# Time mix: side work of the scan steps laid out by a table of 64 steps, mixing on ScalarE and GpSimd

## The edit

- `extras` reads a table `TIMES` of 4 x 16 steps. A mix is now four items of one tile each. A product of four matmuls is two items of two matmuls, `k-` and `k`, both into the same bank, and so are the layer norm's and the low-rank products. The VectorE parts `lscale` and `lin` are two items of two tiles.
- The mixing was one VectorE instruction a tile, (bank + bias) x `sx`, and one GpSimd add of `xa` for two tiles. Now ScalarE adds the bias as it empties the bank, and GpSimd multiplies by `sx` and adds `xa`, one instruction each a tile. The mix banks come from ScalarE's ring.
- `w2` is loaded without the zero rows: the mix product uses 32 rows of it and of `lora`.
- The bonus vector is multiplied once into the matrix of the head sum (`bonus_sum`), and `k` x `r` moves from VectorE to GpSimd.
- GpSimd's splitting of `v` uses a tile of its own (`v_rest`) and not `std`.

```diff
@@ -81,7 +81,7 @@
     sb, ps, sem = st.sb, st.ps, st.sem
     W = sb("W", [P, 5, FT, D])
     w1 = sb("w1", [P, FT, MIX * DM])
-    w2 = sb("w2", [P, MIX, D])
+    w2 = sb("w2", [P, 2, D])
     d1 = sb("d1", [P, FT, DD])
     d2 = sb("d2", [P, D])
     vec = sb("vec", [P, len(RV), FT])
@@ -89,7 +89,7 @@
     prev = sb("prev", [P, B, 2, FT])
     mean_of = sb("mean_of", [P, P])
     head_mean = sb("head_mean", [P, P])
-    head_sum = sb("head_sum", [P, P])
+    bonus_sum = sb("bonus_sum", [P, FT, P])
     rep = sb("rep", [P, 4, P], BF16)
     sel = sb("sel", [P, 4, 32])
     eps_t = sb("eps", [P, 1])
@@ -103,6 +103,7 @@
     std = sb("std", [P, T])
     r, k, w = (sb(n, [P, 2, T]) for n in "rkw")
     v, g = sb("v", [P, T]), sb("g", [P, T])
+    v_rest = sb("v_rest", [P, T])
     v_part = sb("v_part", [P, 3, T], BF16)
     v_st = sb("v_st", [P, 2, 4, T], BF16)
     bonus = sb("bonus", [P, T])
@@ -136,27 +137,36 @@
     MIXES = "wvkrg"
     STREAM = {"k": 0, "w": 1, "v": 2, "r": 3, "g": 4}
     SLOT = {"r": 0, "k": 1, "v": 2, "g": 3}
-    LN = ["lmean", "lvar", "lrec0", "lrec1", "lscale", "sx", "lin", "lora"]
-    FRONT = LN + ["mixw", "mixv", "dec", "v", "mixk", "mixr", "mixg", "k", "r", "w"]
+    MIX_OF = {f: [f"mix{f}{t}" for t in range(FT)] for f in MIXES}
+    LN = ["lmean-", "lmean", "lvar-", "lvar", "lrec0", "lrec1", "lscale0", "lscale1", "sx", "lin0", "lin1",
+          "lora0-", "lora0", "lora1-", "lora1"]
+    FRONT = LN + MIX_OF["w"] + MIX_OF["v"] + ["dec-", "dec", "v-", "v"] + MIX_OF["k"] + MIX_OF["r"] + MIX_OF["g"] + [
+        "k-", "k", "r-", "r", "w"]
+    AFTER = ["k-", "k", "v-", "v", "r-", "r", "w"]
     GROUP_NORM = ["att", "gmean", "gvar", "grec0", "grec1", "gscale", "out0", "out1", "out2", "out3"]
-    DVE_USES = {"bonus": 1, "gmean": 1, "lmean": 1, **{f"out{i}": 1 for i in range(FT)}, **{"mix" + f: FT for f in MIXES}}
-    ACT_USES = {"gvar": 1, "lvar": 1, "lora": 2, "dec": 1, **{f: 1 for f in "kvrwg"}}
+    DVE_USES = {"bonus": 1, "gmean": 1, "lmean": 1, **{f"out{i}": 1 for i in range(FT)}}
+    ACT_USES = {"gvar": 1, "lvar": 1, "lora0": 1, "lora1": 1, "dec": 1, **{f: 1 for f in "kvrwg"},
+                **{name: 1 for f in MIXES for name in MIX_OF[f]}}
+    TIMES = [
+        [["r-"], ["r"], ["k-"], ["k", "att"], ["rku", "w"], ["gmean"], ["bonus", "v-"], ["v"],
+         ["gvar", "mixg0"], ["grec0", "mixg1", "mixg2"], ["grec1", "mixg3"], ["gscale"], ["g-"], ["g", "out0"],
+         ["out1", "out2"], ["out3"]],
+        [["lmean-"], ["lmean"], ["k-"], ["k", "att"], ["rku", "w", "lvar-"], ["lvar", "gmean"], ["bonus", "v-"], ["v"],
+         ["gvar", "r-"], ["r", "grec0"], ["grec1"], ["gscale", "g-"], ["g", "lrec0"], ["out0", "lrec1"],
+         ["out1", "out2", "lscale0"], ["out3", "lscale1"]],
+        [["r-", "sx"], ["r"], ["k-", "lin0"], ["k", "att", "lin1"], ["rku", "w"], ["gmean", "lora0-"],
+         ["lora0", "bonus"], ["v-"], ["v", "gvar"], ["lora1-", "grec0"], ["lora1", "grec1"], ["gscale", "g-"],
+         ["g", "mixw0"], ["out0", "mixw1", "mixw2"], ["out1", "out2", "mixw3"], ["out3", "mixv0", "mixv1"]],
+        [["mixv2", "mixv3"], ["mixk0", "mixk1"], ["mixk2", "mixk3"], ["att", "mixr0", "mixr1"],
+         ["rku", "mixr2", "mixr3"], ["gmean", "dec-"], ["dec", "bonus"], ["v-"], ["v", "gvar"], ["grec0", "k-"],
+         ["grec1", "k"], ["gscale", "g-"], ["g", "w"], ["out0", "r-"], ["r", "out1"], ["out2", "out3"]],
+    ]
 
     def extras(ft, j, first=False, last=False):
 
-        names = {2: ["rku"] if first else ["att", "rku"], 5: ["bonus"], 12: ["g"]}.get(j, [])
-        if not first:
-            names = names + {5: ["gmean"], 8: ["gvar"], 9: ["grec0"], 10: ["grec1"], 11: ["gscale"],
-                             13: ["out0", "out1"], 14: ["out2"], 15: ["out3"]}.get(j, [])
-        if ft < FT - 1:
-            names = names + {1: ["k"], 6: ["v"], 8: ["r"], 10: ["w"]}.get(j, [])
-        if not last:
-            names = names + {
-                1: {3: ["lmean"], 7: ["lvar"], 13: ["lrec0"], 14: ["lrec1"], 15: ["lscale"]},
-                2: {2: ["sx"], 4: ["lin"], 9: ["lora"]},
-                3: {1: ["mixw"], 3: ["mixv"], 6: ["dec"], 7: ["mixk"], 8: ["v"], 10: ["mixr"], 11: ["k"], 13: ["mixg"],
-                    14: ["r"], 15: ["w"]}}.get(ft, {}).get(j, [])
-        return names
+        dropped = GROUP_NORM * first + FRONT * (first or last) if ft in (0, FT - 1) else FRONT * last
+        kept = AFTER if ft < FT - 1 else []
+        return [name for name in TIMES[ft][j] if name not in dropped or name in kept]
 
     def count(uses, tiles, last=False):
 
@@ -186,6 +196,14 @@
     def after(b, ft):
         return (b, ft + 1) if ft + 1 < FT else (b + 1, 0)
 
+    def of(name, b, ft):
+
+        if name in GROUP_NORM:
+            return before(b, ft)
+        if name in AFTER:
+            return after(b, ft)
+        return ((b, 0) if ft == 0 else (b + 1, 0)) if name in FRONT else (b, ft)
+
     rep_f = streams["g"][:, 0, :].rearrange("p (j m) -> p j m", j=4)
 
     block = ctx.enter_context(nc.Block())
@@ -241,9 +262,13 @@
             pe.wait_ge(act_free, base[1] + max(n + 1, RING))
             return act_bank[n % RING]
 
-        def product(bank, weights, rows, m=P):
-
-            for kt in range(FT):
+        def product(name, take, weights, rows, m=P):
+
+            full = name[-1] != "-"
+            bank = opened.pop(name) if full else take()
+            if not full:
+                opened[name[:-1]] = bank
+            for kt in range(FT)[FT // 2:] if full else range(FT)[:FT // 2]:
                 mm = nc.tensor.matmul(bank[0:m, :], weights[:, kt], rows[:, kt], start=kt == 0, stop=kt == FT - 1)
             return mm
 
@@ -268,16 +293,21 @@
         def extra(name, b, ft):
 
             n = b * FT + ft
-            if name in SLOT:
-                pe.wait_ge(mixed, (b * MIX + MIXES.index(name) + 1) * 2)
-                product(act_take(), W[:, SLOT[name], :, ft * P:(ft + 1) * P], streams[name]).then_inc(act_full, 1)
+            if name[0] in SLOT and name[1:] in ("", "-"):
+                f = name[0]
+                if name[1:] == "-":
+                    pe.wait_ge(mixed, (b * MIX + MIXES.index(f) + 1) * FT)
+                mm = product(name, act_take, W[:, SLOT[f], :, ft * P:(ft + 1) * P], streams[f])
+                if name == f:
+                    mm.then_inc(act_full, 1)
             if name == "w":
                 pe.wait_ge(dec_done, b + 1)
                 nc.tensor.matmul(act_take()[:], d2[:, ft * P:(ft + 1) * P], dec[:], start=True, stop=True)\
                     .then_inc(act_full, 1)
             if name == "bonus":
                 pe.wait_ge(rku_done, n + 1)
-                nc.tensor.matmul(dve_take()[:], head_sum[:], bonus[:], start=True, stop=True).then_inc(dve_full, 1)
+                pe.wait_ge(summed, FT)
+                nc.tensor.matmul(dve_take()[:], bonus_sum[:, ft], bonus[:], start=True, stop=True).then_inc(dve_full, 1)
             if name == "gmean":
                 pe.wait_ge(att_done, n + 1 + 2)
                 nc.tensor.matmul(dve_take()[:], head_mean[:], att[:], start=True, stop=True).then_inc(dve_full, 1)
@@ -289,30 +319,38 @@
                 pe.wait_ge(gated, n + 1)
                 nc.tensor.matmul(dve_take()[:], W[:, 4, ft, mt * P:(mt + 1) * P], og[:], start=True, stop=True)\
                     .then_inc(dve_full, 1)
-            if name == "lmean":
-                bank = dve_take()
-                for kt in range(FT):
-                    mm = nc.tensor.matmul(bank[:], mean_of[:], x[:, b, kt, :], start=kt == 0, stop=kt == FT - 1)
-                mm.then_inc(dve_full, 1)
-            if name == "lvar":
-                pe.wait_ge(squared, b + 1)
-                bank = act_take()
-                for kt in range(FT):
-                    mm = nc.tensor.matmul(bank[:], mean_of[:], u[:, kt, :], start=kt == 0, stop=kt == FT - 1)
-                mm.then_inc(act_full, 1)
-            if name == "lora":
-                pe.wait_ge(lora_in, b * FT + FT)
-                product(act_take(), w1[:, :, 0:P], u).then_inc(act_full, 1)
-                product(act_take(), w1[:, :, P:MIX * DM], u, MIX * DM - P).then_inc(act_full, 1)
+            if name in ("lmean-", "lmean"):
+                mm = product(name, dve_take, over_tiles(mean_of[:]), x[:, b])
+                if name == "lmean":
+                    mm.then_inc(dve_full, 1)
+            if name in ("lvar-", "lvar"):
+                if name == "lvar-":
+                    pe.wait_ge(squared, b + 1)
+                mm = product(name, act_take, over_tiles(mean_of[:]), u)
+                if name == "lvar":
+                    mm.then_inc(act_full, 1)
+            if name in ("lora0-", "lora0"):
+                if name == "lora0-":
+                    pe.wait_ge(lora_in, b * FT + FT)
+                mm = product(name, act_take, w1[:, :, 0:P], u)
+                if name == "lora0":
+                    mm.then_inc(act_full, 1)
```

(155 more changed lines are left out.)

## The program it belongs to

```python
xn = _ln(x, ln1_w, ln1_b)
sx = _token_shift(xn, state[:, i1])            
xxx = jnp.tanh((xn + sx * maa_x) @ maa_w1).reshape(b, l, 5, 1, EXTRA_MAA)
xxx = jnp.matmul(xxx, maa_w2).reshape(b, l, 5, E)
x5 = xn[:, :, None] + sx[:, :, None] * (maa_stack + xxx)
w = jnp.exp(-jnp.exp(time_decay + jnp.tanh(x5[:, :, 1] @ decay_w1) @ decay_w2))
r = (x5[:, :, 3] @ Wr.T).reshape(b, l, H, S)
k = (x5[:, :, 0] @ Wk.T).reshape(b, l, H, S)
v = (x5[:, :, 2] @ Wv.T).reshape(b, l, H, S)
g = jax.nn.silu(x5[:, :, 4] @ Wg.T)

def step(s, rkvw):
    r_t, k_t, v_t, w_t = rkvw
    a = k_t[:, :, :, None] * v_t[:, :, None, :]
    out = jnp.einsum('bhk,bhkd->bhd', r_t, u * a + s)
    return (a + w_t[:, :, :, None] * s, out)
xs = tuple((jnp.moveaxis(t, 1, 0) for t in (r, k, v, w)))
_, outs = jax.lax.scan(step, s0, xs)
...
att = ((a4 - m) * jax.lax.rsqrt(var + EPS)).reshape(b, l, E) * gn_w + gn_b
x = x + att * g @ Wo.T
```

## Where the time went without the edit

| what | us |
|---|---|
| time, median of 3 runs (4922.2 to 4927.93) | 4927.68 |
| the profiled execution, its own time | 4932.09 |
| span of its profile | 4930.4 |

### Its profile

One profiled execution on the slowest core, in us unless ns is written; L12 is line 12 of the kernel. 1 busy time (PEld: TensorE's weight loads), 2 busy tenths in 40 slices (PEclk: granted clock), 3 DMA queues, 4 the chain that ended last, 5 costly groups with the idle time before them and its releaser, 6 DMA issues. The chain is left out here.

```text
span 4930.4 us, 53834 instructions
## 1 busy us (share of the span) xinstructions
PE 3985.6 (81%) x16610; PEld 1794.6 (36%) x16610; DVE 3336.2 (68%) x4187; ACT 1511.0 (31%) x2168; POOL 1754.0 (36%) x1151
## 2 busy tenths in 40 slices
PE   6998989689977778776765998988986777777668
PEld 2333333267732222221542333333332222222236
DVE  4767676343248888887655777676773888888854
ACT  1323332321112222221312545454452222222232
POOL 1655665510024545453530000000000554545544
PEclk8999999899989999998887999999998998999879
DMA  3111111100020000001033231313201000000000
GB/s 125 50 36 62 34 50 37 69 13 0 1 77 23 16 15 15 15 23 52 17 118 56 54 77 40 74 29 82 50 12 70 23 15 19 19 15 15 15 35 26
DMA packets 73979, 193.96 MB, mean 39 GB/s; under 512 B 11888, under 2 KB 34160, under 8 KB 67440
## 3 DMA queue, kind: packets, MB, share of 16 engines
q1 hardware_dynamic: 69680, 165.57, 12.1%
q0 software_dynamic: 4032, 25.17, 1.5%
HBM read 147.05 MB, written 42.99 MB: 39 GB/s over the span
## 5 line engine op out<-in xcount | busy, mean ns | idle before, releaser
L2356 DVE TENSOR_REDUCE gq_mx<-gq_dve_bank 128x1 f32<-128x512 f32 x1024 | 658.6, 686 | 137.2 <-PE gq_dve_bank L2136 103.1
L2531 ACT ACTIVATE gq_probs<-gq_score 128x1024 f32<-128x1024 f32 x512 | 506.6, 1023 | 507.2 <-PE gq_score L2154 504.7
L1530 POOL TENSOR_TENSOR at_total<-at_total,at_probs 128x1024 f32<-128x1024 f32 x192 | 449.6, 2375 | 68.6 <-ACT at_probs L1490 68.6
L663 POOL TENSOR_TENSOR L1tm_states<-L1tm_states,L1tm_r 128x512 f32<-128x512 f32 x256 | 332.2, 1300 | 324.4 <-DVE L1tm_states L397 323.4
L663 POOL TENSOR_TENSOR L3tm_states<-L3tm_states,L3tm_r 128x512 f32<-128x512 f32 x256 | 332.2, 1300 | 324.3 <-DVE L3tm_states L397 323.2
L1490 ACT ACTIVATE at_probs<-at_score 128x1024 f32<-128x1024 f32 x256 | 250.8, 1022 | 589.6 <-PE at_score L1202 539.3
L2136 PE MATMUL gq_dve_bank<-gq_k_st,gq_q_st 48*128 48x512 f32 x1024 | 258.0, 500 | 125.9 <-DVE gq_mx L2356 98.2
L1371 DVE TENSOR_REDUCE at_mx<-at_dve_bank 128x1 f32<-128x512 f32 x512 | 316.2, 682 | 46.9 <-PE at_dve_bank L1185 44.9
L397 DVE TENSOR_TENSOR_SCAN L3tm_states<-L3tm_w,L3tm_states,L3tm_kv_bank 128x512 f32<-128x512 f32 x256 | 324.9, 1269 | 4.0 <-ACT L3tm_w L568 3.9
L397 DVE TENSOR_TENSOR_SCAN L1tm_states<-L1tm_w,L1tm_states,L1tm_kv_bank 128x512 f32<-128x512 f32 x256 | 324.8, 1269 | 4.0 <-ACT L1tm_w L568 3.9
L2040 POOL CAST gq_q_hi<-gq_qf 128x512 fp32r<-128x512 f32 x16 | 9.8, 610 | 820.1 <-DVEq L2343 820.1
(11 more groups left out here) (402 smaller groups left out, 7933.0 us busy)
## 6 DMA issues: line engine op xcount, KB each, us to landing
at_k_st<-k_parts SPq DMA_DIRECT2D x48, 256.0 KB, 4.5
gq_q_st<-q_parts SPq DMA_DIRECT2D x96, 128.0 KB, 4.3
at_ctxT<-context SPq DMA_DIRECT2D x4, 2048.0 KB, 7.4
k_parts<-at_k_part SPq DMA_DIRECT2D x16, 512.0 KB, 2.6
L1tm_v_st<-v_parts SPq DMA_DIRECT2D x16, 512.0 KB, 3.4
L1cm_mask_b<-L_mask SPq DMA_DIRECT2D x4, 2048.0 KB, 7.2
gq_ctxT<-context POOLq DMA_DIRECT2D x4, 2048.0 KB, 9.5
gq_mask<-L_mask POOLq DMA_DIRECT2D x16, 512.0 KB, 5.3
```

Of the source, the lines that this page charges most:

```text
L663: nc.gpsimd.tensor_tensor(at, at, r[:, ft % 2], ALU.mult).then_inc(rs_done, 1)
L1530: nc.gpsimd.tensor_tensor(heads, probs[unit][:] if kt == 1 else heads, probs[i % 4][:], ALU.add)\
L2356: nc.vector.tensor_reduce(mx[:, h, qt, half:half + 1], full(base)[:], AX_X, ALU.max).then_inc(dve_free, 1)
L2531: nc.scalar.activation(probs[i % 4][:], score[unit][:], ACT.Exp).then_inc(score_free, 1)
```

## Timing with the edit

New time over old: 1.0057, so slower.

The changed kernel takes 4955.59 us (median of 5 runs, 4951.87 to 4966.2) against 4927.93 us before (5 runs): 1.0057 times the time, 95% interval 1.004 to 1.0073. It is slower by about 28 us; the forecast was 156 us faster.

A forecast was written before the change was run, and what follows sets the result against it. Both time mixes were taken as bound by VectorE with short stalls; 141 - 45 - 12 = 84 us a time mix, 168 for both, taken as 156 for TensorE's limit: 4772 us, range 4700 to 4880.

The forecast's parts named there:

- VectorE's work: Scan steps, per time mix: 60 mixing instructions at 0.75 us, 45 us, and the bonus product, 20 us, leave VectorE.
- waits for mixing products: Scan steps, per time mix: three quarters of VectorE's 48.1 us of waits before the mixing go, 36 us.
- waits for the matmuls that replicate `v`: Before the outer products, 88.7 us, mostly replication wait: splitting products and spreading side work takes about half of it, 40 us.
- GpSimd's lag: Three batches mixing inside the scan steps: GpSimd needs 49 us against VectorE's 26; charged 15 us a batch, 45 us.
- a longer front ahead of the first scan step: First batch's chain ahead of the scans: a multiply for each of twenty tiles, 23 us on GpSimd, partly hidden; charged 12 us.
- The waits: VectorE's waits in the scan steps, per time mix: 36 us before the mixing and 40 us of replication wait go.
- the forecast's half: Splitting products and spreading side work takes about half of VectorE's replication wait, 40 us a time mix.
- its only charge for TensorE: Both time mixes: gain taken as 156 us, not 168, as TensorE, busy 626 us, would be near its limit.
- The strongest way to be slower: GpSimd's lag empties the ring of eight states, replication wait gives nothing back: -16 us a time mix, 4960 us; slower 0.10.
- Its half about the replicating matmuls: Part of the strongest way to be slower: nothing comes back from the replication wait, where 40 us was forecast.
- 35 us a batch: In the strongest way to be slower, each of three batches stalls 35 us instead of 15, 105 us a time mix.

## Review

### Why the prediction was wrong

The prediction took 141 us out of the scan steps of a time mix (65 us of VectorE's work, 36 us of its waits for mixing products, 40 us of its waits for the matmuls that replicate `v`), added 45 us for GpSimd's lag and 12 us for a longer front ahead of the first scan step, and forecast 4772 us. The kernel took 4955.59 us, slower than before (1.0057, 1.004 to 1.0073). The step that failed is the price of GpSimd's lag, and with it the tacit one that TensorE's clock stays as it was.

**The main cause** is that the mixing now overloads GpSimd and, behind it, runs TensorE at its lower clock of 1.2 GHz. GpSimd's load alone takes the whole gain; with it gone, the clock still takes 110 of the 190 us that are there to gain. With GpSimd's multiply left out the changed kernel took 4852 us; with mixing matmuls over all 128 rows in place of 32, it took 4961 us; with both it took 4742 us, against 4932 us for the kernel before on that chip. The 128 rows bring the higher clock back only together with the lighter GpSimd: the granted clock of the front was 0.72 in the changed kernel, 0.72 without the multiply, 0.86 with 128 rows and 1.00 with both.

- **VectorE's work.** Right in kind and near in size: in the scan steps of the first time mix its busy time fell from 716 to 662 us, 54 us where 65 were forecast. Two of the instructions that stayed became slower, the low-rank input (928 to 1049 ns) and the group norm's scale (726 to 865 ns); why they did wasn't tried.
- **The waits.** Forecast to fall by 76 us, less 45 us for the lag; VectorE's idle time in the scan steps went from 121 to 160 us instead. Even with both causes out it fell only to 88 us (745.1 us of steps, 656.9 us busy), so this term was too large by itself. Of the 48.1 us of waits for mixing products, 25.0 us lay in the front, where the kernel before also mixes, so 23.1 us and not 36 could go from the scan steps. The waits for replicating matmuls in the first time mix went from 80.1 to 85.7 us, and with both causes out to 37.6 us, near the forecast's half. And a wait came that the forecast doesn't have: the bonus instruction on VectorE, which waited for nothing before, waited 35.9 us for its matmul, which now needs `k` x `r` from GpSimd, and still 21.8 us with both causes out. No run put `k` x `r` back on VectorE, so how much of this is due to that move stays open; TensorE's own waits for the product were 15.6 us in the changed kernel. In sum: steps of 744 us with both causes out, 90 us below the 834 before, where the forecast had 141 us before its charge for the lag.
- **GpSimd's lag.** Seen as a mechanism, down to the reduction on TensorE that waits for the states, but too small and partly in the wrong place. GpSimd's own times were near those forecast (1.27 and 1.18 us for the two instructions of a mixed tile, where 1.17 each was taken); what they do to the engines behind them was not. Step 6 of feature tile 3, in which the mixing stands, takes 15.0 us and not 2.2: TensorE waits 5.72 us for the states, then runs at its lower clock, then waits 1.66 us for `k` x `r`, and VectorE waits 12.16 us in one piece. Leaving the multiply out gains 44 us of steps and 8.5 us of front in the first time mix as the kernel is. With mixing matmuls over 128 rows, as in the kernel before, the same edit gains 80 us of steps and 17 us of front (824.3 to 743.8 us, 1484.3 to 1467.4 us). The forecast had charged 45 and 12 us for the whole lag. It had also missed the four tiles of `g` in feature tile 0: 52.0 us there against 45.5 before; TensorE waits up to 7.3 us there for GpSimd's `g`, 21.1 us in all.
- **TensorE's clock.** This step was not in the prediction at all. The forecast took every TensorE duration at the clock of before and treated the 32-row matmuls as no change; its only charge for TensorE was 12 us for both time mixes. With the lighter GpSimd, going back to 128 rows gains 110 us of the whole kernel (4852 to 4742 us); in the kernel before, going to 32 rows costs 55 us (4987 against 4932 us).
- **The strongest way to be slower** was named as the emptying of the state ring by GpSimd's lag, with 4960 us. The time came out within 5 us of it, but by luck, not by that sum. Its half about the replicating matmuls held: their waits gave nothing back (80.1 and 85.7 us). But the scans, which a full ring would hold up, waited 0.1 us in all; the lag reached VectorE through TensorE's order. And 35 us a batch is more than the 15 us (44 / 3) that leaving the multiply out gave back in the changed kernel; the front grew by 22 us where it had 12, and the clock was not in it.

Why one edit hides the other can be read in tile 3. With 128 rows TensorE did four passes in 1.88 us instead of 3.78 us, reached the reduction of the states earlier and waited there for 13.02 us instead of 5.72 us; the tile took 71.8 us instead of 69.3. With the multiply out, TensorE was busy for 54.9 of the tile's 59.0 us at a granted clock of 0.80: now its passes were the limit. Only with both did the tile fall to 51.2 us. A mixing product at the lower clock, in the changed kernel with 32 rows and in the kernel before with 128 rows in a stretch in which TensorE was at 1.2 GHz too, reads:

```profile
1863.42 3.78 PE L346 MATMUL L1tm_act_bank<-L1tm_lora,L1tm_w 32*128 32x512 f32 x4
```

```profile
2073.30 3.78 PE L311 MATMUL L1tm_dve_bank<-L1tm_lora,L1tm_w 128*128 128x512 f32 x4 [4.03 <-DVE L1tm_streamv L474]
```

The Trainium skill, "TensorE: Matmul & The Clock Gate", section "Why this matters for your kernels", says that a single matmul over 32 rows takes the time of one over 128 rows. The two lines agree: 3.78 us for four passes either way at the lower clock. What differed is how much of the time TensorE spent there.

### What to carry to other kernels

When work moves off the bounding engine, count the receiving engine's load over the very steps in which it falls: GpSimd was busy for 546 of 822 us of steps, which looks as if a third were free, and for 41 of 42 us where the mixing stood. Cutting the mixing matmuls from 128 to 32 rows saved no time in a pass at the same clock and cost 55 us in the kernel before, so try full rows in stretches that TensorE limits, and compare the granted clock by stretch, not only busy time. Where an experiment that removes a suspected cause gains nothing, remove it together with its rival before acquitting it: 0 us and 103 us alone were 213 us together.

### What the runs showed of the hardware

- Mixing matmuls over 32 rows, back to back, left TensorE at 1.2 GHz for long stretches, though it was busy nearly all of the time: a granted clock of 0.70 in the front of the kernel before with 32 rows (58.60 of 59.60 us busy), against 1.00 with 128 rows (39.35 of 42.34 us busy). In the kernel before, three quarters of the 128 rows met zero weights; with 128 rows and GpSimd's multiply left out they met other numbers for four of the five mixes. Both had 1.00 in the front, so with these two sets of values it was the number of rows that made the difference.
- A wait lowers the clock too, whatever the rows: with 128 rows and the full load on GpSimd, TensorE waited 13.02 us for the states and then took 1.94 us for eight reduction passes, where 1.07 us is the time at the higher clock.
- GpSimd's float32 product of 128x512 took 1.26 us and VectorE's 0.68 us on the same size, with one operand in PSUM. The Trainium skill, "GPSIMD Engine Reference", section "Elementwise — side-by-side cycle accounting", gives a ratio of 1.96 between the two engines for a tensor_tensor add of 2048 float32 elements; here it is 1.26 / 0.68 = 1.85 for 512 elements in each partition, close to the page.
